# Sparse mixture of experts for six of eight batches: tokens scattered by expert through DRAM and run in 31 blocks of 256 rows

### What is the reference?

```
# x: 8 batches x 512 tokens x 256, float32
x = x + attention(layernorm(x))          # 16 heads of 64, causal, softmax over 512 keys
xt = layernorm(x).reshape(-1, 256)       # 4096 tokens
gates = softmax(xt @ gate_w)             # 8 experts
topk_g, topk_i = top_k(gates, 2)
tok_w = topk_g.sum(axis=-1)              # one weight for both experts of a token
sel = (topk_i[:, :, None] == arange(8)).any(axis=1)
h = gelu(einsum('nd,edh->enh', xt, w1) + b1)     # w1: 8 x 256 x 128
y = einsum('enh,ehd->end', h, w2) + b2           # w2: 8 x 128 x 256
x = x + einsum('end,ne,n->nd', y, sel, tok_w)
```

### What does the change do?

The expert layer of batches 0 to 5 becomes sparse. During attention, two batches behind, each batch is normalised and transposed, its gate logits are taken with small matmuls, two experts are selected, and two small matmul groups count how many earlier tokens chose the same expert, which gives each token two row numbers. GpSimd scatters the normalised rows to those rows of a DRAM buffer with eight indirect DMAs a batch. In the last batch of attention VectorE works out tables that give each of 31 blocks of 256 rows its first row and its expert. After attention SyncE loads a block from the row in the table, TensorE transposes it and runs the up and down products, GpSimd copies the weights of the block's expert to a fixed place, and the result goes to a second DRAM buffer. Batches 6 and 7 then run as before, all experts on all tokens, while GpSimd gathers each token's two result rows with 48 indirect DMAs and VectorE adds them to x. The loop helpers for a register as the batch number are gone; all indices are constants. Some lines of unchanged kind (the loops over heads, the tables' arithmetic, the zero padding) are left out.

```diff
+NSPARSE = 6
...
+    V1_AT, V0_AT = (1, 4, 5, 6), (9, 14, 15, NH)
+    O1_AT, O0_AT = (2, 3), (10, 11)
+    XNT_AT, MXT_AT = (7, 8), (12, 13)
...
+    GB = 2 * P
+    REGION = NS * SEQ + GB
+    NBLK = 2 * NS * SEQ // GB + NE - 1
+    SPARE_ROWS = (NE - 1) * GB
+    NROWS = NE * REGION + SPARE_ROWS
+    NXG = NYG = 4
...
+    xs = nc.dram_tensor("grouped_x", [NROWS, D], F32, kind="Internal").ap()
+    ys = nc.dram_tensor("grouped_y", [NBLK * GB, D], F32, kind="Internal").ap()
...
+            for e in range(NE):
+                end = sp.value_load(tab_end[0:1, e:e + 1], min_val=e * REGION, max_val=e * REGION + NS * SEQ)
...
+            def load_block(j):
+                row = sp.value_load(tab_row[0:1, j:j + 1], min_val=0, max_val=NROWS - GB)
+                need(sp, xgT_ready, j - NXG + 1)
+                sp.dma_start(xg[j % NXG], xs[bass.ds(row, GB), :].rearrange("(p s) d -> p (s d)", s=2))\
+                  .then_inc(d_xg[j % NXG], 16)
+            def store_block(j):
+                sp.wait_ge(yg_ready, j + 1)
+                sp.dma_start(ys[j * GB:(j + 1) * GB, :].rearrange("(p s) d -> p (s d)", s=2), yg[j % NYG])\
+                  .then_inc(d_yg[j % NYG], 16)
...
+            for j in range(NBLK):
+                store_block(j)
+                if j + NXG < NBLK:
+                    load_block(j + NXG)
...
+            def scatter(r, tiles):
+                if tiles[0] == 0:
+                    pool.wait_ge(route_step, routed(r, SLOTS))
+                for t in tiles:
+                    for k in range(2):
+                        pool.indirect_dma_start(xs, bass.IndirectOffsetOnAxis(ap=index[:, r, t, k:k + 1], axis=0),
+                                                xn[:, t, :], None).then_inc(d_scatter, 16)
...
+                    if h in (4, 5) and 0 <= b - 2 < NS:
+                        scatter(b - 2, (0, 1) if h == 4 else (2, 3))
...
+            def block_weights(j):
+                e = pool.value_load(tab_exp[0:1, j:j + 1], min_val=0, max_val=NE - 1)
+                if j == 0:
+                    pool.wait_ge(sc_ready, 3 * NH * NB)
+                    pool.wait_ge(moe_w_lo, 1)
+                need(pool, hg_up, j - 1)
+                need(pool, hg_ready, j - 1)
+                pool.tensor_copy(b1_now[:, j % 2:j % 2 + 1], b1_sb[:, bass.ds(e, 1)])
+                pool.tensor_copy(w1_now[j % 2].rearrange("p (r n) -> p r n", r=2),
+                                 w1_both[:, :, bass.ds(e * (NC * CAP), NC * CAP)]).then_inc(w1_copied, 1)
+                if j == 0:
+                    pool.wait_ge(moe_w_lo, 2)
+                need(pool, yg_down, j - 1)
+                pool.tensor_copy(w2_now[j % 2].rearrange("p (r n) -> p r n", r=2),
+                                 w2_both[:, :, bass.ds(e * D, D)]).then_inc(w2_copied, 1)
...
+            def gather(r):
+                need(pool, got_used, r - 1)
+                for t in range(NT):
+                    for k in range(2):
+                        at = (k * NT + t) * D
+                        pool.indirect_dma_start(got[r % 2][:, at:at + D], None, ys,
+                                                bass.IndirectOffsetOnAxis(ap=index[:, r, t, k:k + 1], axis=0))\
+                            .then_inc(d_got[r % 2], 16)
...
+            pool.wait_ge(tab_step, TAB_ALL)
+            for i in range(NYG):
+                pool.wait_ge(d_yg[i], 16 * len(range(i, NBLK, NYG)))
+            for r in range(NS):
+                gather(r)
...
+            def xg_hi(j):
+                act.wait_ge(xgT_ready, j + 1)
+                need(act, hg_up, j - 1)
+                act.activation(xgT[j % 2][0], xgT_bank[j % 2][:, :], ACT.Copy).then_inc(xgT_hi, 1)
+            def hidden(j):
+                act.wait_ge(hg_up, j + 1)
+                act.wait_ge(w1_copied, j + 1)
+                need(act, hg_lo, j - 1)
+                act.activation(hg[j % 2], hg_bank[j % 2], ACT.Gelu, bias=b1_now[:, j % 2:j % 2 + 1])\
+                   .then_inc(hg_ready, 1)
+                act.wait_ge(hg_ready, j + 1)
+                need(act, yg_down, j - 1)
+                act.activation(hg_parts[j % 2][0], hg[j % 2], ACT.Copy).then_inc(hg_hi, 1)
...
+            def slots(r):
+                link = linker(r, SLOTS)
+                at = logit[:, :, :]
+                dve.wait_ge(place_ready, r + 1)
+                link(dve.tensor_tensor(at, place_part[:, 0:NT, :], base[:, :].unsqueeze(1).broadcast_to(tile_bc),
+                                       ALU.add))
+                link(dve.tensor_tensor(base[:, :], base[:, :], place_part[:, NT, :], ALU.add))
+                link(dve.tensor_tensor(at, at, sel[:, :, :].bitcast(F32), ALU.mult))
+                link(dve.tensor_reduce(place[:, 0, :], at, AX.X, ALU.max))
+                link(dve.tensor_reduce(place[:, 1, :], at, AX.X, ALU.add))
+                link(dve.tensor_tensor(place[:, 1, :], place[:, 1, :], place[:, 0, :], ALU.subtract))
+                link(dve.tensor_copy(index[:, r, :, :].rearrange("p t k -> p k t"), place[:, :, :]))
...
+                    if 0 <= b - 2 < NS:
+                        if h == 0:
+                            gates(b - 2)
+                            compare(b - 2)
+                        if h == 1:
+                            select(b - 2)
+                            token_weights(b - 2)
+                    if b == 0 and h == 8:
+                        weight_lo(gate_raw[:, :, :], gates_w[:, :, 0, :], gates_w[:, :, 1, :], gates_hi, 1, gates_lo)
+                    if b == NB - 1 and h == 8:
+                        block_tables()
...
+            def xg_lo(j):
+                dve.wait_ge(xgT_hi, j + 1)
+                dve.tensor_tensor(xgT[j % 2][1], xgT_bank[j % 2][:, :], xgT[j % 2][0].bitcast(F32), ALU.subtract)\
+                   .then_inc(xgT_lo, 1)
+            def hidden_lo(j):
+                dve.wait_ge(hg_hi, j + 1)
+                dve.tensor_tensor(hg_parts[j % 2][1], hg[j % 2], hg_parts[j % 2][0].bitcast(F32), ALU.subtract)\
+                   .then_inc(hg_lo, 1)
+            def block_output(j):
+                dve.wait_ge(yg_down, j + 1)
+                need(dve, d_yg[j % NYG], 16 * (j // NYG))
+                dve.tensor_copy(yg[j % NYG], yg_bank[j % 2][:, :]).then_inc(yg_ready, 1)
...
+            def combine(r):
+                parts = got[r % 2]
+                dve.wait_ge(d_got[r % 2], 16 * 2 * NT * (r // 2 + 1))
+                dve.tensor_tensor(parts[:, 0:NT * D], parts[:, 0:NT * D], parts[:, NT * D:2 * NT * D], ALU.add)\
+                   .then_inc(got_sum, 1)
+                dve.wait_ge(got_sum, r + 1)
+                for t in range(NT):
+                    last = dve.scalar_tensor_tensor(x_tiles(r, t, 1), parts[:, t * D:(t + 1) * D], tok_w[:, r, t:t + 1],
+                                                    x_tiles(r, t, 1), ALU.mult, ALU.add)
+                last.then_inc(got_used, 1)
...
+                    if (m, e) in COMBINE_AT:
+                        combine(COMBINE_AT[m, e])
...
+            def places(r):
+                pe.wait_ge(route_step, routed(r, SELECT))
+                every = ones[:, 0:1].broadcast_to([P, P])
                 for t in range(NT):
+                    pe.matmul(place_part[:, NT, :], every, sel[:, t, :], start=(t == 0), stop=(t == NT - 1))
+                pe.matmul(place_part[:, 0:NT, :], earlier[:, :], sel[:, :, :], start=True, stop=False)
+                for t in range(NT - 1):
+                    last = pe.matmul(place_part[:, t + 1:NT, :], every,
+                                     sel[:, t:t + 1, :].broadcast_to([P, NT - 1 - t, NE]),
+                                     start=False, stop=(t == NT - 2))
+                last.then_inc(place_ready, 1)
...
+                    if h == 2 and 0 <= b - 2 < NS:
+                        pe.wait_ge(sc_masked, 4 * head + 4)
+                        places(b - 2)
+                    if h == 15 and b > 0:
+                        pe.wait_ge(sc_masked, 4 * head + 2)
+                        logits(b - 1)
...
+            def logits(r):
+                pe.wait_ge(gates_lo, 1)
+                unit = ("mxt", r, NC - 1)
+                pe.wait_ge(aux_free, aux_at[unit] + 1)
+                bank = logit_part if r <= NS else route_bank
                 for t in range(NT):
+                    for i, (c, part) in enumerate(itertools.product(range(NC), range(2))):
+                        last = pe.matmul(bank[:, 2 * NE * t:2 * NE * (t + 1)],
+                                         xnT[:, parts_buffer(unit), part, c, t * P:(t + 1) * P],
+                                         gates_w[:, c, :, :].rearrange("p r e -> p (r e)"),
+                                         start=(i == 0), stop=(i == 2 * NC - 1))
+                last.then_inc(logits_ready, 1)
...
+            def block_transposes(j):
+                pe.wait_ge(d_xg[j % NXG], 16 * (j // NXG + 1))
+                need(pe, xgT_lo, j - 1)
+                for c in range(NC):
```

(102 more changed lines are left out.)

1303 lines of the change are left out of this document (677 added, 626 removed).

### What did one profiled run look like?

One profiled execution on the slowest core, in us unless ns is written; L12 is line 12 of the kernel. 1 busy time (PEld: TensorE's weight loads), 2 busy tenths in 40 slices (PEclk: granted clock), 3 DMA queues, 4 the chain that ended last, 5 costly groups with the idle time before them and its releaser, 6 DMA issues.

```text
span 1147.6 us, 19592 instructions
## 1 busy us (share of the span) xinstructions
PE 1093.2 (95%) x6744; PEld 865.8 (75%) x6744; DVE 702.6 (61%) x2139; ACT 817.0 (71%) x2040; POOL 343.0 (30%) x556
## 2 busy tenths in 40 slices
PE   4999999999999999999999999999998799999997
PEld 3777777778777777778777777787776588888887
DVE  4855666566657565666666665755566555555554
ACT  3887878787878778787878787878788455555543
POOL 3332323332423233323333342323235111111110
PEclk9999999999999999999999999999999899999999
DMA  5421111111211111111211111112122000000001
GB/s 201 147 55 38 38 38 37 38 37 39 56 36 39 37 38 37 38 37 38 56 37 38 37 39 37 38 37 57 37 65 66 1 19 19 19 15 5 19 19 37
DMA packets 24338, 49.54 MB, mean 43 GB/s; under 512 B 2960, under 2 KB 15280, under 8 KB 24240
## 3 DMA queue, kind: packets, MB, share of 16 engines
q1 hardware_dynamic: 24240, 48.29, 15.6%
HBM read 10.53 MB, written 4.19 MB: 13 GB/s over the span
## 4 chain that ended last, share of the span: by engine, by line
PE 75%; ACT 13%; DVE 7%; issue 4%; DMA 0%; POOL 0%; DVEq 0%; ACTq 0%
PE kq_bank L955 18%; PE aux_bank L955 16%; PE z_bank L1036 11%; PE pt_bank L1017 8%; PE sc_bank L1003 8%; PE sc_bank L1091 6%; ACT s_sb L504 3%; PE pt_bank L955 3%; ACT pt_sb L516 3%; ACT q_stk L497 2%; DVE s_sb L736 2%; ACT k_dup L490 1%; PE aux_bank L981 1%; DVE k_dup L715 1%; DVE pt_sb L919 1%
## 5 line engine op out<-in xcount | busy, mean ns | idle before, releaser
L417 POOL TENSOR_SCALAR s_sb<-s_sb,row_inv 128x512 f32<-128x512 f32 x488 | 254.1, 538 | 542.2 <-DVE row_inv L745 539.1
L504 ACT ACTIVATE s_sb<-s_sb,neg_max 128x512 f32<-128x512 f32 (+3 forms) x512 | 282.7, 558 | 7.8 <-DVE neg_max L736 6.0
L736 DVE CUSTOM_DVE_ANT_0 s_sb<-sc_bank,mask 128x512 f32<-128x512 f32 (+3 forms) x512 | 220.5, 487 | 105.6 <-PE sc_bank L1003 105.2
L955 PE MATMUL kq_bank<-xnT,w_split 128*128 128x512 f32 x960 | 261.3, 408 | 8.4 <-DVE w_split L659 3.7
L955 PEld LDWEIGHTS kq_bank<-xnT,w_split 128*128 128x128 f32 x960 | 170.3, 190 | 72.0 <-issue 31.1
L516 ACT ACTIVATE pt_sb<-pt_bank 128x512 f32<-128x512 f32 (+1 forms) x384 | 199.5, 520 | 24.2 <-PE pt_bank L1017 23.5
L1017 PE MATMUL pt_bank<-ident,s_sb 128*128 128x128 f32 x1280 | 187.6, 277 | 20.7 <-ACT pt_sb L516 15.6
L1003 PEld LDWEIGHTS sc_bank<-k_dup,q_stk 128*128 128x128 f32 x1024 | 170.9, 188 | 21.3 <-DVE neg_max L736 0.8
L1003 PE MATMUL sc_bank<-k_dup,q_stk 128*128 128x512 f32 (+3 forms) x1024 | 176.2, 314 | 0.0
L1017 PEld LDWEIGHTS pt_bank<-ident,s_sb 128*128 128x128 f32 x1280 | 140.1, 141 | 42.5 <-issue 28.5
L1036 PE MATMUL z_bank<-pt_sb,v_sb 128*64 128x512 f32 (+3 forms) x1024 | 167.7, 449 | 2.2 <-DVE zT L756 2.2
(11 more groups left out here) (111 smaller groups left out, 1014.0 us busy)
## 6 DMA issues: line engine op xcount, KB each, us to landing
k_dup<-k_dup SPq DMA_DIRECT2D x128, 256.0 KB, 3.5
x_sb<-x SPq DMA_DIRECT2D x8, 512.0 KB, 7.6
y<-x_sb SPq DMA_DIRECT2D x8, 512.0 KB, 2.9
v_sb<-w SPq DMA_DIRECT2D x8, 256.0 KB, 4.2
pt_sb<-wk_t SPq DMA_DIRECT2D x1, 1024.0 KB, 6.4
pt_sb<-wq_t SPq DMA_DIRECT2D x1, 1024.0 KB, 8.4
s_sb<-wv_t SPq DMA_DIRECT2D x1, 1024.0 KB, 10.5
pt_sb<-wo_t SPq DMA_DIRECT2D x2, 512.0 KB, 4.8
```

The lines of the kernel that those rows point to most:

```text
L417: last = pool.tensor_scalar(s, s, row_inv[:, h % 2, t:t + 1], 1.0, ALU.mult, ALU.mult)
L504: act.activation(s, s, ACT.Exp, bias=neg_max[:, h % 2, t:t + 1], scale=-1.0, accum_out=row_sum[:, h % 2, t:t + 1]).then_inc(exp_done, 1)
L736: dve.tensor_tensor_reduce(out=s_sb[:, h % 2, S_AT[t]:S_AT[t] + n], in0=sc_bank[unit][:, at:at + n], in1=mask[:, SEQ - n:SEQ], scale=-SCAL ...
L955: last = pe.matmul(out_ap, s, v, start=(n == 0), stop=(n == len(terms) - 1))
```

### How fast was the old version?

| | value |
|---|---|
| time, median of 3 | 1147.83 us (1147.77 to 1150.76) |
| profiled execution | 1149.54 us, span 1147.6 us |
| TensorE matmul busy | 1093.2 us, 95% of the span |
| ScalarE busy | 817.0 us, 71% |
| VectorE busy | 702.6 us, 61% |
| GpSimd busy | 343.0 us, 30% |
| chain that ended last | PE 75%, ACT 13%, DVE 7%, issue 4% |
| expert layer, VectorE operation of 128x32 | 0.19 us each |
| expert layer, VectorE subtraction of 128x512 | 0.69 us each |

### What was predicted before the run?

TensorE was taken to bound both attention and experts. 880 + 40 (added to attention) + 100 (31 blocks) + 66 (end), with 4 us of start and tail, gave 1090 us, range 1050 to 1135.

### What happened to the run time?

The kernel now needs 3.4% more time.

The kernel with the change takes 1189.26 us (median of 4 runs, 1184.49 to 1191.16) against 1148.92 us before (median of 4, 1147.77 to 1150.76). The ratio is 1.0344 with a 95% interval of 1.0316 to 1.0371: 3.4% slower, where 5% faster was forecast.

A forecast was written before the change was run, and what follows sets the result against it.

The forecast's parts named there:

- Where the saving starts: Expert layer: 64 expert units and side work take about 268 us from 880 to the end; new sum starts at 880.
- The load that stands behind a store: Blocks: load j+4 issued only after block j's result is copied; 6.3 us for two blocks, 100 us for 31.
- Attention: Six attention batches: transposes, small matmuls and stalls add 35 us, plus 5 us for the tables.
- The stalls: Attention: VectorE's twenty chained small operations and GpSimd's eight scatters before its divisions cost 3 us a batch, by estimate.
- The strongest way to a slower kernel: Indirect DMAs hold GpSimd over 2 us each: attention 70 us more, end 100 us, about 1160 us; slower 0.10.
- The end: Two dense batches beside 48 gathers of about 1.2 us, combine steps holding VectorE: 66 us rather than 56.
- start and tail: Whole kernel: 4 us added to the sum of attention, blocks and end.

The follow-up runs named there:

- the fastest version: Six repairs, last combine step moved, small matmuls last in their heads and reciprocals first, against the kernel before: 1094.61 us, ratio 0.9529.
- the kernel with six repairs: Loads ahead, scatters early, statistics later, tables and weights in pieces, ScalarE exponential for the power operation, on the kernel with the change: 1104.59 us.

### Why was the prediction wrong?

The forecast was 1090 us, 5% faster, and the kernel takes 1189.3 us, 3.4% slower. **The main cause of the slower kernel is that attention grew by 72 us, where 40 us were forecast, while the whole expert part, blocks, gathers and dense batches, gained only 39 us.** Much of both is the order of the work and not its price. With the same transfers and the same matmuls in another order, and an exponential on ScalarE in place of the power operation between the gathers, the kernel takes 1094.6 us. Attention is 35 us longer than before even there.

**Where the saving starts.** The forecast let the old expert layer run from 880 us to the end, 268 us, and let the new blocks start at 880 plus the cost added to attention. The trace shows the last head at 885.4 us and the first down product at 912.1 us. The experts proper took 235.5 us; the 27 us ahead of them (last head, last output products, weights) stay in the new kernel, where they are 28 us. Some 32 us were counted as saved that nobody removed. This is the plainest error of the sum, and a window from the first down product would have shown it.

**The load that stands behind a store.** This step was right in kind. The forecast said that the load of a block is issued behind the result of an earlier one and that this sets 3.2 us a block; measured were 3.5 us, 108.8 us for the blocks against 100. In one turn of two blocks the time from the copy to the start of the load was 1.1 us instead of 0.5, and that from the landed load to the copy 2.7 us instead of 2.1; the landing took 2.7 us instead of 3. With the loads issued as soon as their buffers were free, a block took 2.10 us, TensorE's work, the waits for loads fell from 36.7 us to none and the block stretch from 108.8 to 67.9 us. The kernel took 1144.2 us in a single run, beside 1149.2 us for the one before. That one order of issue is worth 41 us, about the whole loss.

**Attention.** 40 us were forecast for it: for each of six batches 0.9 us of transposes, about 2 us of small matmuls and 3 us of stalls by estimate, and 5 us for the tables. The stalls are the term that was far too small. Batches 2 to 6 grew by 11.2 us each on average (541.4 to 597.2 us for the five), batch 6 from 108.2 to 120.4 us. In batch 6 TensorE's busy time grew by 7.6 us, from 106.6 to 114.2, though transposes, logits and counting matmuls are less than 4 us of work. The rest goes with slower matmuls: the granted clock of the batch (the share of TensorE's full speed that the profile shows) was 0.97 instead of 1.00, 3.6 us of 120. What was missed is that VectorE works in order, and that a wait in it reaches TensorE. Four such waits were shown by moving them:

- the next batch's normalisation waited for the scatters to land (15.9 us in five batches). With the scatters one head earlier batches 2 to 6 were 14 us shorter, and the kernel took 1169.1 us, 20 us less;
- the counting matmuls waited in the middle of a head for masks of the same head. With them and the logits last in their heads, and the reciprocals first, batches 2 to 6 were 14 us shorter, and it took 1169.1 us too. The reciprocals alone gave nothing (1184.1 us);
- layernorm statistics and routing steps stood in the same head. With the statistics three heads later batches 2 to 6 were 7 us shorter, and it took 1179.3 us;
- 30 chained table operations held VectorE for 9.3 us and TensorE for 7.6 us. In four pieces the five heads around them were 6.3 us shorter, the last batch 4.3 us, and the kernel took 1179.9 us.

These aren't fully independent, so their sum isn't the attention loss. After all of them an attention batch still takes 114.0 us, 5.8 more than before. Part of that is there already in batch 1, which has the transposes and logits but no selection: 112.0 us against 108.3 in the kernel with the change. What the rest waits for stays open.

**The strongest way to a slower kernel.** The forecast named it as indirect DMAs that hold GpSimd for over 2 us each, with late divisions. The outcome it priced, 70 us for attention and 1160 us in all, was close for attention, but that is luck: its mechanism isn't what happened. An indirect DMA holds GpSimd for 0.95 us plus 0.30 us, and the heads in which the scatters are issued are nearly as long as before, 6.3 us for head 4, and 6.7 or 7.1 us instead of 6.7 for head 5.

**The end.** 66 us were forecast, on gathers of about 1.2 us, and 87.6 us were measured. A gather is 1.25 us, as estimated. Left out were the 5.46 us power operation in their midst, 4.3 us from the last down product to the first gather, the landing of the last gather (2.9 us), and, above all, what stands behind the last combine step, 13 us from 1169.4 to 1182.4 us: the combine's add and its four multiply-adds, one expert's low part, the last down product and the result. With gathers and combine steps left out, so that six batches keep only their attention part, the kernel took 1163.2 us: they cost 26 us. Even then this part took 64 us, and 56 us had been counted for it. The gathers still set the end of the fastest version.

**The account.** 1090 + 32 (start of the experts) + 34 (attention and the passage behind it, 74 against 40) + 9 (blocks) + 22 (end) - 4 (counted for start and tail) is 1183 us; the span is 1182.4 us. That the reordered kernel comes near 1090 us doesn't bear the sum out either: its blocks take 66 us and not 100, its end takes 80 us and not 66, and its passage to the experts is still 27 us long.

### What carries over to other kernels?

When a layer is replaced, measure it in windows that begin where its steady work begins: the passage into it stays. When a queue both loads ahead and stores results, put the load where its buffer comes free and not behind the store; moving the loads was worth 41 us here. A wait placed in the order of an engine that is only 62% busy can still stop the one that sets the time, so place each wait one stage behind what it waits for, and split long chains of small operations into pieces.

### What did the runs show of the hardware?

A VectorE division that began beside a long GpSimd operation ended only when that had ended. VectorE's division of 128x384 took 4.68 us beside GpSimd's subtraction of 128x2048 (4.72 us), and a VectorE operation of 128x64 took 3.93 us beside the second such subtraction. The kernel before has the same: 2.59 us for one division. Not every operation is held: a VectorE reduction of 128x256 took 0.42 us beside the same second subtraction. The trace agrees with the Trainium skill, "SBUF — State Buffer", section "Who interferes with whom": a VectorE operation in a two-port mode and a GpSimd operation exclude one another, and the second waits for the whole of the first. In which mode the division ran, no row here shows. In eight pieces GpSimd's work took 5.91 us instead of 4.72, and the held-up head was 3.1 us shorter.

TensorE's clock fell after waits of its own. After 7.56 us without work the next six matmuls took 2.93 us, at a granted clock of 0.50, the 1.2 GHz level, against 1.40 us at 2.4 GHz. After another wait, of 1.95 us, the granted clock was 0.65 in the next 4.9 us. In the block stretch it was 0.95 while the loads were late, 0.97 with the loads ahead alone, and 1.00 in the kernel with six repairs. The Trainium skill, "TensorE: Matmul & The Clock Gate", section "What's actually happening", says that activity is what releases the throttle, and these rows agree. So a wait costs more than its length.

The power operation on GpSimd over 128x32 elements took 5.46 us, longer than four indirect DMAs (5.0 us).
